# Graph-attention stack, opening loads: twelve batches of x loaded one at a time in the first layer instead of in one transfer

**Profile.** How to read it: one execution, slowest core, us unless ns; L and a number is a source line. 1 busy time by engine, 2 the same in 40 slices (tenths; PEclk the granted TensorE clock), 3 DMA queues, 4 the chain that set the end, 5 groups by cost and what they waited for, 6 DMA issues and landing times.

```text
span 1973.1 us, 51833 instructions
## 1 busy us (share of the span) xinstructions
PE 1888.3 (96%) x22292; PEld 1169.6 (59%) x22292; DVE 1632.1 (83%) x1944; ACT 1248.5 (63%) x2299; POOL 574.9 (29%) x440
## 2 busy tenths in 40 slices
PE   7999889999999899999999999999999999999994
PEld 6888767677888544554545545545455454554553
DVE  6999868878999777878888788888887888888875
ACT  3777776655877676566566665665656656656552
POOL 1233368862333200113122121231221312213124
PEclk9999999999999999999999999999999999999997
DMA  6000000000000001010110110101101011011011
GB/s 178 4 3 3 3 1 1 1 1 3 3 4 3 12 23 44 13 50 6 45 39 12 50 32 20 39 12 50 39 12 51 9 42 39 12 50 38 13 35 27
DMA packets 57068, 50.59 MB, mean 26 GB/s; under 512 B 36232, under 2 KB 39368, under 8 KB 56840
## 3 DMA queue, kind: packets, MB, share of 16 engines
q1 hardware_dynamic: 54936, 46.85, 9.1%
q10 hardware_dynamic: 1904, 0.43, 0.1%
HBM read 25.76 MB, written 4.72 MB: 15 GB/s over the span
## 4 chain that ended last, share of the span: by engine, by line
PE 64%; DVE 1%; DMA 0%; ACT 0%; issue 0%; POOL 0%; SPq 0%; ACTq 0%; DVEq 0%; POOLq 0%
PE fourth_ps_out L1689 24%; PE fourth_ps_scores L1639 9%; PE fourth_ps_out L1704 6%; PE fourth_ps_scores L1642 6%; PE fourth_ps_scores L1645 6%; PE fourth_ps_scores L1663 2%; PE fourth_ps_prep L1579 2%; PE fourth_ps_scores L1666 2%; PE fourth_ps_scores L1672 1%; PE fourth_ps_scores L1669 1%; PE fourth_ps_prep L1589 1%; PE fourth_ps_prep L1571 1%; PE fourth_ps_prep L1620 0%; PE fourth_ps_prep L1549 0%; PE fourth_ps_prep L1564 0%; PE fourth_ps_prep L1561 0%
## 5 line engine op out<-in xcount | busy, mean ns | idle before, releaser
L1234 DVE TENSOR_TENSOR fourth_weights<-fourth_weights,keep_mask 128x1024 f32<-128x1024 f32 x512 | 660.8, 1332 | 99.1 <-ACT fourth_weights L1480 96.2
L1480 ACT ACTIVATE fourth_weights<-fourth_ps_scores 128x1024 f32<-128x1024 f32 x512 | 496.9, 1024 | 333.9 <-PE fourth_ps_scores L1645 297.9
L1689 PE MATMUL fourth_ps_out<-fourth_weights,fourth_x_stage 128*64 128x512 f32 x2048 | 497.1, 605 | 0.3 <-DVE fourth_weights L1234 0.3
L615 DVE SCALAR_TENSOR_TENSOR additive_weights<-additive_ps_row,additive_gain,keep_mask 128x1024 f32<-128x1024 f32 x256 | 319.4, 1267 | 2.7 <-ACT additive_ps_row L730 2.7
L852 PE MATMUL additive_ps_out<-additive_values,additive_weights 128*64 128x65 f32 x8192 | 286.3, 227 | 30.9 <-DVE additive_weights L615 24.3
L852 PEld LDWEIGHTS additive_ps_out<-additive_values,additive_weights 128*64 128x64 f32 x8192 | 259.6, 140 | 56.0 <-DVE additive_weights L615 37.2
L1689 PEld LDWEIGHTS fourth_ps_out<-fourth_weights,fourth_x_stage 128*64 128x64 f32 x2048 | 124.2, 136 | 245.6 <-issue 215.6
L1639 PE MATMUL fourth_ps_scores<-fourth_g_high,fourth_x_high 64*128 64x512 f32 x1024 | 229.6, 445 | 2.1 <-ACT fourth_weights L1480 2.1
L1639 PEld LDWEIGHTS fourth_ps_scores<-fourth_g_high,fourth_x_high 64*128 64x128 f32 x1024 | 95.7, 183 | 201.0 <-ACT fourth_weights L1480 95.4
L1642 PE MATMUL fourth_ps_scores<-fourth_g_high,fourth_x_low 64*128 64x512 f32 x1024 | 202.2, 391 | 0.0
L1645 PE MATMUL fourth_ps_scores<-fourth_g_low,fourth_x_high 64*128 64x512 f32 x1024 | 200.7, 388 | 0.0
(11 more groups left out here) (243 smaller groups left out, 2741.0 us busy)
## 6 DMA issues: line engine op xcount, KB each, us to landing
fourth_recip_wide<-recip_out SPq DMA_DIRECT2D x128, 128.0 KB, 2.9
opening_adj<-in_adj SPq DMA_DIRECT2D x8, 512.0 KB, 8.0
fourth_x_high<-fourth_x_high SPq DMA_DIRECT2D x32, 128.0 KB, 2.4
fourth_x_low<-fourth_x_low SPq DMA_DIRECT2D x32, 128.0 KB, 2.3
fourth_h_high<-fourth_h_high SPq DMA_DIRECT2D x32, 128.0 KB, 2.7
fourth_h_low<-fourth_h_low SPq DMA_DIRECT2D x32, 128.0 KB, 2.4
out<-keep_x SPq DMA_DIRECT2D x15, 256.0 KB, 2.6
dens_out<-fourth_mixture SPq DMA_DIRECT2D x64, 4.0 KB
```

The source lines that it names most:

```text
L615: dve.scalar_tensor_tensor(out=weights[t % RING][:, :], in0=ps_row[s][:, :], scalar=gain[s][:, t:t + 1], in1=keep.mask[:, t, :].bitcast(F3 ...
L1234: dve.tensor_tensor(buf, buf, keep.mask[:, st.t, cols(half)].bitcast(F32).unsqueeze(1) .to_broadcast([P, 2, HALF]), ALU.mult).then_inc(wei ...
L1480: act.activation(weights[st.slot + half][:, :], ps_scores[half][:, :], ACT.Exp)\
L1689: last = pe.matmul(ps_out[rows(g), cols(half)], x_stage[st.s][:, st.t % PER_BANK, st.t // PER_BANK, :], weights[st.slot + half][:, cols(g) ...
```

**Old kernel.**

| what | value |
|---|---|
| median of three runs | 1974.04 us (1972.91 to 1974.85) |
| profiled execution, its own time | 1975.19 us |
| span of the profiled execution | 1973.1 us |
| PE busy | 1888.3 us (96%) |
| DVE busy | 1632.1 us (83%) |
| ACT busy | 1248.5 us (63%) |
| POOL busy | 574.9 us (29%) |
| queue of the data transfers (q1) | 46.85 MB, 9.1% of the 16 DMA engines' span |
| queues of kind "instruction" (q8, q14) | 176 and 52 packets, 2.88 and 0.43 MB |

**Reference program.**

```python
x: (16, 1024, 64) float32      adj: (1024, 1024) int32

def _L0_gnn_ref(h, W, a, adj):
    Wh = jnp.einsum('bni,io->bno', h, W)
    s1 = Wh @ a[:Fout, 0]
    s2 = Wh @ a[Fout:, 0]
    e = leaky_relu(s1[:, :, None] + s2[:, None, :], negative_slope=0.2)
    e = e + where(adj == 0, -1e9, 0.0)[None, :, :]
    attention = softmax(e, axis=2)
    return elu(jnp.einsum('bnm,bmo->bno', attention, Wh))

x = _layernorm(x + _L0_gnn_ref(x, L0_gnn_W, L0_gnn_a, adj))   # additive attention: where the change acts
x = _layernorm(x + _L1_gnn_ref(x, ...))                       # attention by feature
x = _layernorm(x + _L2_gnn_ref(x, ...))                       # additive attention, other weights
x = _layernorm(x + _L3_gnn_ref(x, ...))                       # dot-product attention, four heads and one more
```

**Patch.** The one transfer of x for batches 4 to 15 becomes twelve transfers of one batch each. SP issues the one of batch b only when DVE has divided batch b - 4 of the first layer (`mixed_ready` counts two for each batch), and when the transfer before it has landed. PE waits before `turn_x(b)` for the transfer of its own batch, once in each of the steps, where it waited once for all.

```diff
@@ opening(), sync() @@
             sp.dma_start(keep.bias_rows[at:at + 1, h, :], ins["L3_gnn_bh"][h:h + 1, :]).then_inc(keep.dot_loaded, 16)
-        sp.dma_start(keep.x[:, 4:BATCH, :, :], x_rows(ins)[:, 4:BATCH, :, :]).then_inc(keep.x_loaded[1], 16)
+
+        for b in range(4, BATCH):
+            sp.wait_ge(additive.mixed_ready, 2 * (b - 3))
+            if b > 4:
+                sp.wait_ge(keep.x_loaded[1], 16 * (b - 4))
+            sp.dma_start(keep.x[:, b, :, :], x_rows(ins)[:, b, :, :]).then_inc(keep.x_loaded[1], 16)
 
@@ additive_layers(), turn_x(b) @@
         if b == 1:
             pe.wait_ge(keep.x_loaded[0], 16)
-        if b == 4:
-            pe.wait_ge(keep.x_loaded[1], 16)
+        if 4 <= b < BATCH:
+            pe.wait_ge(keep.x_loaded[1], 16 * (b - 3))
```

**Effect.** About level: a run takes 0.37% less time than it did.

| | before | changed |
|---|---|---|
| median | 1974.96 us (1972.91 to 1977.79, 6 runs) | 1967.29 us (1966.08 to 1968.54, 6 runs) |
| ratio, 95% interval | 1 | 0.9963 [0.9953, 0.9973] |
| span of the profiled execution | 1973.1 us | 1964.7 us |
| PE busy / DVE busy | 1888.3 / 1632.1 us | 1885.6 / 1632.6 us |

The ratio is worth 7.3 us, with an interval of 5.3 to 9.3 us: faster by more than 0.2%, and by more than forecast (1969.5 us, range to 1968.2).

The account below looks back on a forecast made before the run. The prediction took DVE to bound the first layer, with all later layers following it. 1974.04 - 4.80 = 1969.24 us, plus a little for the short transfers, gave 1969.5 us, range 1968.2 to 1972.0 us.

Parts of the forecast that it names:

- PE's stop is an instruction fetch behind the transfer: First layer, batch 0: PE's 3.38 us stop on "issue" was read as its instruction stream held up behind the 3 MB transfer.
- it goes because the transfer leaves the stretch: Batch 0: with only small transfers left there, PE should keep up and the division start near 37.9 instead of 42.68 us.
- DVE sets the pace of the first layer: First layer: DVE takes 13.22 us from batch 0's division to batch 1's, and the second begins with no wait.
- the stop and the slow clock lie inside DVE's wait and aren't added: Batch 0: PE's 3.38 us stop and 0.56 clock were counted within DVE's 4.80 us of waiting.
- the lead is carried whole to the end: All layers: as DVE bounds the first layer and later layers follow it, the 4.80 us gain should reach the end whole.
- the short transfers may cost up to 1 us: First layer: twelve transfers, each 1.2 us of full DMA engines, should make no reader wait; up to 1 us was allowed.
- The term for the removed wait: First layer, batch 0: DVE's 4.80 us wait before the division was subtracted from 1974.04 us.
- An allowance of 0.3 us for the short transfers: First layer's twelve transfers: "a little" added to 1969.24 us, giving 1969.5 us.
- The strongest way to the other side: Each of twelve short transfers stops PE 1.2 us: 9.6 us slower, 1983.6 us; chance of slower by over 0.2%: 0.05.

**Why the prediction had the cause and the sign right, and the size too small.**

**The main cause.** The single 3 MB transfer of x kept one 16 KB packet of PE's instructions from being delivered for 5 us. PE stood still for 3.4 us (3.8 us in a second execution) while DVE's weights lay ready, went on at half the clock for a while (1.4 us lost, 2.2 us in the second), and DVE, which sets most of the pace of the first layer, waited 4.8 us (6.0 us) to divide batch 0. In the changed kernel it waits 0, and divides batch 0 4.7 us sooner in one pair of traces and 5.85 us in the other; at the division of the last batch but one of the last layer the lead is 1923.0 - 1918.9 = 4.1 us and 1924.0 - 1918.0 = 6.0 us. The kernel became 7.3 us faster [5.3, 9.3]; about 5 of them are this.

**That PE's stop is an instruction fetch behind the transfer: right.** It was read from idle time put down to "issue" while the DMA engines were full. Three things in the traces bear it out. When the same transfer was issued some 8 us later, the stop left batch 0 and came back in batch 1 (2.46 us, with the instruction packet 4.8 us late), so it belongs to the transfer and not to that place in the program. In each of four traces with a stop PE went on 1.4 to 1.6 us after that packet was through. And the stop lies at a boundary between blocks of PE's instructions: in the three traces with large transfers issued near 25.5 us it comes after the same 705 records of PE (matmuls, weight loads and waits), though at 34.8, 33.5 and 33.2 us, and with the transfer issued later after 1217, which is 512 more, where a packet comes for every 256 to 258 of them. So PE had used up what had been delivered.

**That it goes because the transfer leaves the stretch: incomplete.** The twelve transfers issued in the old place with no pacing at all leave PE without a stop too, with the DMA engines at a share of 0.8 to 1.3, and take 1968.06 us, ratio 0.9972 [0.9961, 0.9984], against 0.9963 for the paced ones. So the splitting does most of it. The single transfer runs in 1 KB packets of some 84 ns and delays the fetch by 5.0 and 5.3 us; the twelve run in 256-byte packets of some 18 ns and delay two fetches by 1.6 and 1.3 us. Three transfers of 1 MB, also in 1 KB packets, delay it by 2.9 us, stop PE for 1.44 us and take 1970.22 us, so size of packet isn't all of it. Depth of the queue isn't all of it either: with the single transfer issued later, the instruction packet due just as it began to move (34.9 us) was only 1.5 us late, and the next one 4.8 us. Which of the two counts for how much stays open, as no run varied one of them alone. What can be read is the slack: where the fetch was 2.9, 5.0 and 5.3 us late PE stopped for 1.44, 3.38 and 3.83 us, each time some 1.5 us less (2.46 us for 4.8 in batch 1), and at 1.6 us late it didn't stop.

The Trainium skill bears on this in "DMA: Bandwidth & Descriptors", section "Queues, rings and completion order": a DMA engine takes turns between queues only after it has drained a whole packet from one of them, typically 9 to 17 descriptors and at most 64. A packet of the Trainium skill is thus a group of descriptors; if a packet of the profile is one such descriptor, which no run here tests, an estimate by the Trainium skill is 9 x 84 ns = 0.8 us to 17 x 84 ns = 1.4 us of delay behind 1 KB descriptors, and at most 64 x 84 ns = 5.4 us; behind those of 256 bytes it is 0.2 to 0.3 us, and at most 64 x 18 ns = 1.2 us. The 1.5 to 5.3 us measured behind the first lie above the typical figure and within the most; the 1.3 and 1.6 us behind the second lie above both. So the traces agree with longer waits behind larger packets, and don't confirm the rule in size.

**That DVE sets the pace of the first layer: right in the main.** Of a step of 13.2 us DVE waits 0.8 to 0.9 us, once, for a matmul of PE. With DVE held up for about 2.3 us ahead of the first division, 1.2 us were left of it at the second.

**That the stop and the slow clock lie inside DVE's wait and aren't added: right.** The first division moved by 4.67 us, and DVE had waited 4.80: a stop of 3.38 us and 1.43 us that its 91 matmuls took over their 3.05 us at full clock.

**That the lead is carried whole to the end: right to about 2 us.** In the first pair of traces it is 4.67 us at the first division and 4.66 us at the 15th of the first layer, then moves between 4.0 and 6.3 us where one layer passes into the next, and is 4.1 us near the end. In the second pair it is 5.85 us, 6.19 from the next division on, and 6.0 us near the end. It moves with how long TensorE's clock is low at the three places where one layer passes into the next. In the first pair that is 10.2, 6.8 and 3.4 us before and 6.8, 10.2 and 6.8 us changed, and the lead rose to 6.3 us, fell to 4.9 and then to 4.0. In the second pair it is the same in both kernels (6.8, 10.2 and 6.8 us), and the lead moved by under 0.2 us. In the fastest execution of the kernel that issues the single transfer later it is 6.8, 3.4 and 3.4 us, and 3.3 us of delay were made up again there.

**That the short transfers may cost up to 1 us: not so.** From the first division to the 15th the changed kernel takes 185.08 us and the one before 185.07. They were said to be issued about two steps of 13.2 us ahead of their readers; it is less, 17.5 us for the first (issued at 38.97 us, read at 56.5), and still enough, as it landed at 43.17. An instruction packet did come amid that first transfer (40.64 us), and PE didn't stop.

**The size: this is the step that failed.** The term for the removed wait was one execution's 4.80 us, less a little: 4.5 us in all, where 7.3 were measured. Three parts:
- Undersized by about 0.5 us on average: the wait isn't a constant. In a second trace the stop was 0.45 us longer and the low clock after it cost 0.8 us more, so DVE waited 6.03 us. The two pairs of traces give a lead of 4.7 and 5.85 us, mean 5.3.
- An allowance of 0.3 us for the short transfers, which cost nothing.
- About 2 us that no run explains. With DVE held up until the division stands where it stood before the change, 5.3 of the 7.3 us are lost and 2.0 us [0.2, 3.5] remain. The last stretch took 50.1 us in one trace of the kernel before and 45.8 to 47.6 us in the eight other traces, its own second one among them; if the kernel before had it so in every other execution, that would be the 2 us, but two traces can't tell. The record of clocks points to executions that lose clock somewhere: at the same mean granted clock of 0.988 the two kernels are 5.0 us apart (1972.7 and 1967.7 us), and 24 of 65 executions of the kernel before are at 0.985, with 1976.4 us on average, where the changed kernel has none under 0.987. Part of that is the low clock behind the stop itself; the length of the low clock between layers, which differs from one execution to the next (above), is a likely place for the rest, but why the kernel before should lose more there stays open.

The range was too narrow for the same reason: it took one trace's wait as exact, when executions of the kernel before differ by several us (1969.9 to 1978.3 us in 12 runs, against 1966.2 to 1969.0 in 5 of the changed one). The strongest way to the other side, a stop of 1.2 us for each of the twelve transfers, happened in none of them.

**What to carry to other kernels.**

When the trace puts idle time of an engine with a long unrolled program down to "issue" while its inputs are ready, look at the DMA share of that stretch and for the packets of the kind "instruction": here one came 5 us late behind a large load. Then count the engine's instructions up to the stop in two executions: here the count was the same to the instruction while the time differed by 1.3 us. Look at the packet size of such a load in the page as well as at its bytes; splitting it, or bringing it a batch ahead of its reader, cost nothing here. Price the removal of such a stop from more than one execution: here its length and that of TensorE's low clock behind it made 4.8 us in one and 6.0 us in the next.

**What the runs showed of the hardware that wasn't expected.**

- The same 256-byte rows of x went as 1 KB packets in transfers of 12 and of 4 batches, and as 256-byte packets in transfers of one batch, at nearly the same rate when one transfer followed the other (202 GB/s over the single 3 MB, 198 GB/s over the twelve unpaced ones).
- With the DMA engines at a share of 0.8 to 1.3 the instruction packets behind 256-byte packets were 1.6 and 1.3 us late and PE noticed nothing; behind 1 KB packets at 1.1 they were 1.5 to 5.3 us late.
- PE's instructions came in packets of 16 KB, one for some 256 of its records, and PE stopped exactly at such a boundary (705 records in three traces, 705 + 512 in a fourth).
- A stop of PE of 3.4 to 3.8 us was followed by the lower clock (0.50 of full speed from 38.3 to 41.6 us in one trace, from 36.5 to 43.2 us in the other) and cost another 1.4 to 2.2 us, about a third of what DVE waited. It doesn't take a late fetch for that: PE idle for 3.44 us behind a held-up DVE got 0.50 as well, and after a stop of 1.44 us the clock stayed at 1.00.
